# Reordering the turn table of a software-pipelined rotary cross-attention

## The diff under test

The table of the 30 turns of a rotary group is written anew. The same tasks are done, once each. The output projections Y0 and Y1 move from turns 0 and 4 of the next round to turns 24 and 26, behind OX1 in turn 23; OX0 moves from turn 12 to 9; QX1 from turn 29 to turn 0 of the next round; KX0, KX1, KX2 and KX3 stand in turns 20, 22, 27 and 7 (of the next round) instead of 19, 25, 2 and 6 (the last two of the next round). KV items share turns 9, 17, 20, 22 and 27 with others. The gathers GP, GA and the angle steps RA stand one to a turn in successive turns. The table of the layer without rotation is unchanged.

```diff
 GROUP_TURNS = {
     True: (
-        "Y0< KR6< PR0 GP4 GP5", "MX1 KR7< GP6 GP7", "NB1 KX2< W0< PX0", "Q0 RA0 GA4 GA5 GP8 GP9", "Y1< RS0",
-        "Q1 GA6 GA7 GP10 GP11", "KX3<", "QN0 W2< RA1 RA2 GA8 GA9 GP12 GP13", "KV0 QN1", "KV1 QR0 GA10 GA11 GP14 GP15",
-        "KV2 QR1", "KV3 QR2 RA3 GA12 GA13", "OX0 KN0 QR3 GA14 GA15", "KV4 KR0", "KV5 KR1", "KV6 W1 RA4", "MX0", "NB0 QX0",
-        "KV7 RA5", "KX0 KN1", "KV8 KR2", "KV9 KR3", "KV10 RA6", "OX1 N0", "KV11", "KX1 KN2", "KV12 KR4 RA7",
-        "KV13 KR5 NZ0", "KV14 RA8", "QX1 KN3 NX0",
+        "QX1<", "MX1 KR6<", "NB1 KR7<", "Q0", "W0< PR0 GP4", "RS0 GP5", "Q1 GA4 GP6", "KX3< PX0 GA5 GP7 QN0",
+        "KV0 QN1 GA6 GP8", "OX0 KV1 QR0 RA0 GA7 GP9", "KV2 QR1 RA1 GA8 GP10", "KV3 QR2 RA2 GA9 GP11",
+        "KV4 KN0 QR3 W1 RA3 GA10 GP12", "KV5 RA4 GA11 GP13", "KV6 KR0 RA5 GA12 GP14", "KV7 KR1 RA6 GA13 GP15",
+        "MX0 KN1 GA14", "NB0 KV8 KR2 GA15", "QX0 KR3 RA7", "KV9 RA8", "KX0 KV10 N0", "KV11", "KX1 KN2 KV12",
+        "OX1 KR4 NZ0", "Y0 KR5", "KV13", "Y1", "KX2 KV14", "W2", "KN3 NX0",
     ),
```

## The program it belongs to

```python
def _L1_xattn_ref(x, ctx, Wq, Wk, Wv, Wo, ...):      # cut
    q = rope(rms_norm(x @ Wq.T))                      # 16 heads of 128
    k = rope(rms_norm(concat(ctx, x) @ Wk.T))         # 4 key heads
    v = concat(ctx, x) @ Wv.T
    probs = softmax(q @ k.T * SCALE)
    return (probs @ v) @ Wo.T

x = x + _L0_ffn_ref(...)                              # top-2 of 8 experts
x = x + _L1_xattn_ref(_layernorm(x), ctx_2048, ...)
```

## The kernel as it stood

| what | value |
|---|---|
| time, median of 3 | 3569.36 us (3568.56 to 3570.13) |
| profiled execution, time and span | 3569.36 us, 3567.6 us |
| TensorE busy, whole span | 3296.3 us (92%) |
| the attention loop with the table | about 547 to 1687 us |
| busy from 900 to 1200 us | TensorE 294.82, VectorE 201.75, ScalarE 221.07, GpSimd 201.13 us |
| TensorE busy 550 to 600, and 600 to 1640 us | 37.98 of 50, and 1022.5 of 1040 us |
| granted TensorE clock 600 to 1500 us | 1.00 of full |
| one angle step RA on VectorE (L1609) | 0.66 to 1.74 us |

### One profiled run, no edit

How to read it: one execution, slowest core, us unless ns; L and a number is a source line. 1 busy time by engine, 2 the same in 40 slices (tenths; PEclk the granted TensorE clock), 3 DMA queues, 4 the chain that set the end, 5 groups by cost and what they waited for, 6 DMA issues and landing times. The chain is left out here.

```text
span 3567.6 us, 64144 instructions
## 1 busy us (share of the span) xinstructions
PE 3296.3 (92%) x23332; PEld 2854.9 (80%) x23332; DVE 2282.2 (64%) x4533; ACT 2254.2 (63%) x5204; POOL 1560.2 (44%) x1584
## 2 busy tenths in 40 slices
PE   6868957999999999998899999898999999999989
PEld 5658956889989988998666666587999999999888
DVE  7976756776676676666777777535655555555544
ACT  3426745777777777775476676515777777777743
POOL 0002137776676667663220220103555555554534
PEclk8869988999999999999899999999999999999999
DMA  5206522220120121001200000113221111110011
GB/s 191 93 18 234 213 103 69 70 78 31 46 82 31 37 85 37 31 19 37 99 1 38 1 38 1 77 38 116 72 84 60 42 73 42 59 68 31 31 39 39
DMA packets 74457, 227.83 MB, mean 64 GB/s; under 512 B 7780, under 2 KB 29472, under 8 KB 69152
## 3 DMA queue, kind: packets, MB, share of 16 engines
q1 hardware_dynamic: 68288, 184.34, 14.6%
q0 software_dynamic: 3696, 37.68, 2.9%
q10 hardware_dynamic: 2160, 1.71, 0.2%
HBM read 178.60 MB, written 45.11 MB: 63 GB/s over the span
## 5 line engine op out<-in xcount | busy, mean ns | idle before, releaser
L1196 PE MATMUL ps<-a_v_rows,a_ring 128*128 128x129 f32 (+1 forms) x7168 | 934.8, 275 | 15.2 <-DVE a_o_rows L1577 14.6
L1551 DVE SCALAR_TENSOR_TENSOR a_peak<-ps,a_k_rstd,a_peak 128x512 f32<-128x512 f32 (+1 forms) x768 | 575.7, 750 | 557.9 <-ACT a_ring L1317 547.0
L1317 ACT ACTIVATE a_ring<-ps,a_k_rstd 128x512 f32<-128x512 f32 (+1 forms) x896 | 618.2, 691 | 478.6 <-PE ps L1186 439.3
L1196 PEld LDWEIGHTS ps<-a_v_rows,a_ring 128*128 128x128 f32 (+1 forms) x7168 | 874.7, 191 | 35.5 <-issue 18.6
L1438 POOL TENSOR_TENSOR a_ring<-a_ring,a_negb 128x512 f32<-128x512 f32 (+1 forms) x506 | 645.7, 1297 | 266.1 <-ACT a_negb L1326 258.6
L1332 ACT ACTIVATE a_ring<-a_ring 128x512 f32<-128x512 f32 (+1 forms) x896 | 564.5, 633 | 12.4 <-DVE a_ring L1568 11.5
L1184 PE MATMUL ps<-a_qt,a_kt 128*128 128x512 f32 (+1 forms) x896 | 424.2, 473 | 10.1 <-PEq L73 5.0
L1084 PEld LDWEIGHTS ps<-a_wr,a_ct 128*128 128x128 f32 (+1 forms) x2496 | 352.0, 189 | 59.7 <-DVE a_wr L1476 10.7
L1084 PE MATMUL ps<-a_wr,a_ct 128*128 128x256 f32 (+1 forms) x2496 | 373.6, 287 | 22.8 <-DMA a_ct<-ctx_lo 16.1
L1186 PE MATMUL ps<-a_qt,a_kt 128*128 128x512 f32 (+1 forms) x896 | 355.9, 397 | 0.0
L1185 PE MATMUL ps<-a_qt,a_kt 128*128 128x512 f32 (+1 forms) x896 | 354.6, 396 | 0.0
(11 more groups left out here) (465 smaller groups left out, 6018.1 us busy)
## 6 DMA issues: line engine op xcount, KB each, us to landing
a_wr<-a_w SPq DMA_DIRECT2D x96, 512.0 KB, 4.5
a_w<-a_wr SPq DMA_DIRECT2D x32, 512.0 KB, 3.9
a_wr<-a_w SPq DMA_DIRECT2D x48, 256.0 KB, 3.5
a_ct<-ctx_hi SPq DMA_DIRECT2D x8, 1090.0 KB, 5.8
a_ct<-ctx_lo SPq DMA_DIRECT2D x8, 1090.0 KB, 8.5
f_we<-in_f_experts SPq DMA_DIRECT2D x8, 1088.0 KB, 8.7
ctx_hi<-a_ct SPq DMA_DIRECT2D x4, 1602.0 KB, 5.4
ctx_lo<-a_ct SPq DMA_DIRECT2D x4, 1602.0 KB, 9.3
```

The lines of the kernel that those rows point to most:

```text
L1196: ins = pe.matmul(m.ps[:, 6 + i // 2, (i % 2) * 256:(i % 2) * 256 + VW], slot(n)[0:r, i * P:(i + 1) * P], v_rows[u // NG % 2][0:r, t, :], ...
L1317: act.activation(slot(n)[0:r, :], m.ps[0:r, SCORE_BANKS[n % 3], :], ACT.Copy, scale=k_rstd[0:r, g % 2, t:t + 1]).then_inc(kept, 1)
L1551: dve.scalar_tensor_tensor(out=peak[0:r, :], in0=m.ps[0:r, SCORE_BANKS[n % 3], :], scalar=k_rstd[0:r, u // NG % 2, t:t + 1], in1=(slot(n - ...
```

## Measured

Slower: a run takes 1.1% more time than it did.

The changed kernel takes 3605.56 us (median of 3, 3605.4 to 3612.86) against 3569.36 us: 1.0108 times as long, 95% interval 1.0086 to 1.0131, 36 us slower.

What follows compares the result with a forecast made beforehand. TensorE was taken to bound the rotary attention loop, so only its waits could move. Terms -15 + 13 + 10 + 2 + 4 gave +14 us, taken as +11: 3580 us, range 3561 to 3594.

Steps and rivals of the forecast that it cites:

- That TensorE bounds the loop and only its waits can move: Rotary attention loop: TensorE is busy 294.8 of 300 us at full clock, products are unchanged; its waits are 17.5 us.
- The removed waits: Loop: waits for the output rows (15 times) and of Y0 behind QX1 and NX0 (3 times) go, about 15 us.
- Y0 behind OX1: One turn after OX1, Y0 waits for its low half, about 0.9 us, 15 times: +13 us.
- KV12 behind KV11: With two item banks, KV12 waits for KV11's bank, 0.6 to 0.7 us, 15 times: +10 us.
- KV11 behind KX0: In the loop, KV11 standing behind KX0 gives perhaps +2 us.
- The work for the next batch: Angle steps RA0 to RA6 in seven successive turns load VectorE: +1 to 2 us in each of three batches, +4.
- The first group: At the start, GpSimd's queue of gathers and rotations sets the pace in both kernels: 0, plus or minus 3 us.
- The tail: After the loop, the output products leave the tail and cost the same in the loop: no net change.
- The cut from 14 to 11 us because waits hide one another: On the summed terms: waits partly hide one another, so +14 us is taken as +11.

## Afterwards

### Why the forecast had the right side and less than half of the size

The forecast was 3580 us, 11 us slower, at most 3594; measured were 3605.56 us, 36 us slower.

The main cause: the new table lets TensorE wait for VectorE at two places of each of 15 groups, 24.6 of the 40.4 us by which the attention loop grew. Y0, the output projection, stands one turn behind OX1, the turning of the outputs, whose low half VectorE makes only after the running maximum and the shift of that turn: 1.08 us each, 16.2 us. KV12, a key and value projection, shares a turn with the transposition KX1 and needs one of only two PSUM banks for such items, which VectorE has not yet freed from KV11: 0.56 us each, 8.4 us. With Y0 one turn later the kernel took 3591.17 us; with KV12 one turn later 3586.25 us, since that also took 0.5 us off the wait of Y0. With both, and the work for the next batch moved, the kernel took 3582.95 us, and a group without such work took 69.6 us instead of 71.3, the time that it had before the change (69.55 us). In the old table, moving only the two output products and their weight fetch brought the same wait of 1.08 us per group, and 3588.2 us.

The Trainium skill, page "Perfetto Trace Analysis", section "Matmuls", asks that independent matmul groups rotate through PSUM banks so that the reading of one overlaps the next. By that rule, the trace agrees and shows its limit: the items did rotate, but with two banks and an order in which KV12 could start 1.95 us after KV11 while the bank came free after 2.41.

Step by step:

- That TensorE bounds the loop and only its waits can move: right. The loop grew by 40.4 us, from 600 to 1640 us at a granted clock of 1.00 in both kernels. The output products left the tail, which became 2.8 us shorter, the first score product came 3.3 us earlier after the same program (the six other kernels had it between 541.8 and 547.5 us, so this is variation), and the rest of the program was 0.6 us shorter: together 33.6 us, the difference of the two spans.
- The removed waits, forecast at 15 us: too large. The wait for the output rows went from 11.3 to 0.5 us, and the wait of Y0 behind QX1 and NX0 (3.5 us) was gone, but in turn 7 of groups 3, 7 and 11, where the sine occupies ScalarE, it was replaced by one for the exponential (3.2 us), and turns 8 and 9 of these groups took 1.0 and 0.4 us more than in the others. In an ordinary group, without work for a next batch and without the sine, the gain was 0.60 us, and groups 3, 7 and 11 gained 2.4 us beyond that, together: about 11 us in all.
- Y0 behind OX1, forecast at 0.9 us each, 13 in all: 1.08 us each, 16.2. The idle time was 0.82 us as the sampled rows say; each wait cost 0.26 us more, and the weight loads stood idle for 1.23 us. That TensorE loses the difference in getting its weight loads ahead again is a reading of these rows that no run tests alone.
- KV12 behind KV11, forecast at 0.6 to 0.7 us each, 10 in all: 0.56 us each, 8.4. The mechanism was right, and the forecast's own rows give 2.47 - 1.92 = 0.55 us, about 8; the step from there to 10 had no source.
- KV11 behind KX0, forecast at 2 us: 0.28 us each, 4.2.
- KV2 behind OX0, which was not seen: 0.27 us each, 3.8 to 4.
- The work for the next batch, forecast at 4 us in all: this is the step that failed most. The groups 2, 6 and 10 lost 2.8, 4.0 and 4.0 us beyond what other groups lost, 10.8. Spreading the angle steps over every second turn gave back 4.3 us net, so that term was near its size. Left out were PX0 in turn 7, which waits for the bank of Q1 (1.5 us, three times), and the layer-norm statistics N0 in turn 20, which put VectorE behind KV11 (turn 22: 5.25 instead of 4.12 us). With the angle steps alone spread out both turns kept their length; with PX0 and N0 moved away as well they fell to 2.77 and 4.16 us. The parts come to more than the 10.8 us, because the old table lost time for the same work too, 0.35 us in turn 2 and 1.0 in turn 29 of these groups.
- The first group, forecast at 0 plus or minus 3: 2.9 us, just inside. In the first 70 us from the first score product the granted clock was 0.81, against 0.88 before; how much of the 2.9 us is the clock and how much the order of the tasks is not shown. The tail, forecast to be neutral: right (2.8 us from there into group 1).
- The cut from 14 to 11 us because waits hide one another: wrong. The two largest added up: 1.08 + 0.56 = 1.64, and a group fell by 1.66 us with both removed.

From the forecast of 11 us to the 33.6 us of the spans lead, in us: the work for the next batch 6.8, KV2 4, the removed waits 3.6, Y0 3.2, the cut for overlap 3, the first group 2.9, KV11 2.2, a remainder of 0.16 us a group that no term explains 2.4, KV12 -1.6, and -3.9 outside the loop and its tail.

What stays open is how to place the next batch's work at no cost. Put back into its old turns it removed the two waits named above and raised others (turn 9: 4.18, turn 29: 4.14 us), and the kernel took 3607.55 us.

### What to carry to other kernels

In a software pipeline whose bottleneck engine is 98% busy, a new order is judged by two distances for each item: to the item that used its bank before, and to the item whose result it reads, both against the time from the item's start until the slower engine has read it, which was 2.4 to 2.9 us here although VectorE was only 67% busy on the mean. That time depends on where in the turn the item stands: a long independent item between the shared step and a transposition paid twice here. Price such waits by the starts of a recurring instruction rather than by the idle time of the matmul row: idle time showed 18 us more from 600 to 1640 us, the turns 40 in the loop.

### What the runs showed of the hardware

Where only the output products were moved, TensorE waited 3.9 us for the output rows in group 7. Its windows in that kernel (stretch, PE busy, granted clock, DMA) around the wait:

```profile
1055.60:1059.60 4.00, 0.12 (x1) 0.96 0.41 168
1059.60:1062.80 3.20, 3.18 (x15) 0.52 0.00 0
1062.80:1066.00 3.20, 3.20 (x24) 1.00 0.01 3
```

After it the clock was at its lower level of 1.2 GHz and the 16 value products took 3.48 us; in the kernel before, after a wait of 2.49 us at the same place, the clock stayed full and they took 2.02 us:

```profile
1056.90:1058.70 1.80, 1.75 (x16) 1.00 0.24 98
...
1056.95 2.02 PE L1196 MATMUL ps<-a_v_rows,a_ring 128*128 128x129 f32 x16 [2.49 <-DVE a_o_rows L1577]
```

So 1.4 us more of waiting cost 1.5 us more of work. In groups 3 and 11 of the same kernel the wait was 3.89 us too, the granted clock behind it was 0.50, and turns 7 and 8 together cost 2.8 and 2.3 us beyond the longer wait. The Trainium skill, page "TensorE: Matmul & The Clock Gate", Part 1, says that an idle array falls back to half rate and that activity releases it again; these rows agree, with 0.52 of the full clock after the longer wait. The changed kernel itself lost nothing in this way from 600 to 1500 us: its granted clock was 1.00 in all three stretches of 300 us.
